# A graph layer pair and eight experts: routing ahead of normalisation, a rearranged block schedule, and the last expert's output by tiles of 98 slots

### Which function is being tuned?

```python
x = x + rgcn(rgcn_relu(layernorm(x)))        # two layers, 2500 nodes, 40000 edges sorted by dst, 8 types, D = 256
#   rgcn(h) = segment_sum((h @ W[type])[src], dst) + h @ self_w + b
h = layernorm(x)
probs = softmax(h @ gate_w + gate_b)          # 8 experts
idx = argmax(probs); prb = probs[idx]
pos = running count of idx; kept = pos < C    # C = 391 slots an expert
buf[idx, pos] = h                             # dropped where not kept
y = relu(buf @ w1[e] + b1[e]) @ w2[e] + b2[e] # FF = 1024, float32
x = x + nan_to_num(y[idx, pos] * prb * kept, 0, 1e4, -1e4)
```

### What was edited?

It has five parts.

- Six chunks a layer are fetched row by row, not five, and SyncE loads 32 indices at a time, not 8.
- `chunk_sum` has three banks, not four, and `block_sum` three, not two. A block's rows are turned and its self product made 16 to 20 chunks earlier; the GNN bias is split into two `fp32r` parts. All weight steps of the last block but one lie among the last six chunks.
- The gate multiplies the unnormalised rows as soon as a block is added; mean and deviation are applied to the eight scores, with the column sums of the gate's weights. Normalisation moves behind the choice. The batches are 6, 6, 5 and 3 blocks, not 6, 6, 4 and 4.
- `w_hi` and `w_lo` are split into tiles for the first and the second weights.
- In the last expert the second product takes the mid values as the stationary operand, so the result comes out by slots, in four tiles of 98, each scaled, repaired and sent by itself; the bias is a product with ones. The last expert but one is repaired and sent in halves.

```diff
-SUMS = 4
+SUMS = 3
-SINGLE = (62, 122, 182, 242, 302)
+SINGLE = (54, 106, 158, 210, 262, 309)
-INDICES = 8
+INDICES = 32
-BATCHES = ((0, 6), (6, 12), (12, 16), (16, 20))
+BATCHES = ((0, 6), (6, 12), (12, 17), (17, 20))
 def turn_after(b):
-    return min(b * PER_BLOCK + 8, CHUNKS - 5)
+    return max(2, b * PER_BLOCK - 8)
 def self_after(b):
-    return min(b * PER_BLOCK + 12, CHUNKS - 2)
+    return max(6, b * PER_BLOCK - 4)
 def w_steps_after(b, u):
-    first, slots = closes(b) + 2, STEPS_OF if b < NK - 2 else 8
+    first, slots = (closes(b) + 2, STEPS_OF) if b < NK - 2 else (closes(b) + 1, CHUNKS - closes(NK - 2) - 1)
...
-        block_sum = [bank[2 + i][:, 0:D] for i in range(2)]
+        row_tile = [bank[4 + j][0:SLOT_TILE, 0:D] for j in range(SLOT_TILES)]
+        block_sum = [bank[i][:, 0:D] for i in (2, 3, 7)]
...
-                nc.tensor.matmul(block_sum[b % 2], ones[0:1, 0:P], gnn_bias[:, l, :], start=False, stop=False)\
+                nc.tensor.matmul(block_sum[b % len(block_sum)], ones_r[:, :], gnn_hi[:, l, :], start=False, stop=False)
+                nc.tensor.matmul(block_sum[b % len(block_sum)], ones_r[:, :], gnn_lo[:, l, :], start=False, stop=False)\
                     .then_inc(S["self_done"], 1)
...
-            def turn_normed(k, nth=0):
-                pe.wait_ge(normed, nth * NK + k + 1)
+            def turn_x(k, nth=0):
+                pe.wait_ge(L[1]["evicted"], nth * NK + k + 1)
...
-                for b in range(NK - 2, NK):
-                    for u in range(CHUNKS, CHUNKS + 2 * PER_BLOCK):
-                        for w in w_steps_after(b, u):
-                            weight_step(S, l, b, w)
+                for w in range(W_STEPS):
+                    weight_step(S, l, NK - 1, w)
...
-                    V.tensor_tensor(lgs[0], gate_bank[:, k0:k1, :], gate_b[:, None, :].to_broadcast(wide), ALU.add)
+                    V.tensor_tensor(lgs[1], gate_sum[:, None, :].to_broadcast(wide), along(mean[1][:, k0:k1]), ALU.mult)
+                    dve.drain()
+                    V.tensor_tensor(lgs[0], gate_bank[:, k0:k1, :], lgs[1], ALU.subtract)
+                elif step == 1:
+                    dve.drain()
+                    V.tensor_tensor(lgs[0], lgs[0], along(inv_std[1][:, k0:k1]), ALU.mult)
+                    dve.drain()
+                    V.tensor_tensor(lgs[0], lgs[0], gate_b[:, None, :].to_broadcast(wide), ALU.add)
...
+            def route_all(j, nth=0):
+                k0, k1 = BATCHES[j]
+                for step in range(NORM_STEPS + CHOICE_STEPS):
+                    route(j, step, nth)
+                    if step == NORM_STEPS + 2:
+                        normalise(1, k0).then_inc(normed, 1)
+                    if step == NORM_STEPS + 8:
+                        for k in range(k0 + 1, k1):
+                            normalise(1, k).then_inc(normed, 1)
...
-            turn_back(EXPERTS // 2 - 1, 1)
+            def row_products(j, t):
+                at = slice(j * SLOT_TILE, (j + 1) * SLOT_TILE)
+                return products(row_tile[j], mid_hi[:, t, at], mid_lo[:, t, at], second_hi[:, t, :], second_lo[:, t, :],
+                                False, t == FT - 1)
+            pe.wait_ge(last_b2_in, 16)
+            for j in range(SLOT_TILES):
+                nc.tensor.matmul(row_tile[j], ones[0:1, 0:SLOT_TILE], last_b2[:, :], start=True, stop=False)
+            for t in range(FT):
+                if t % 2 == 0:
+                    pe.wait_ge(mid_split, (EXPERTS - 1) * (FT // 2) + (t // 2 + 1))
+                    pe.wait_ge(w2_split, (EXPERTS - 1) * (FT // 2) + (t // 2 + 1))
+                for j in range(2):
+                    last = row_products(j, t)
+                    if t == FT - 1:
+                        last.then_inc(row_tiles, 1)
+            for j in range(2, SLOT_TILES):
+                for t in range(FT):
+                    last = row_products(j, t)
+                last.then_inc(row_tiles, 1)
...
-            for j in range(0, SLOT_TILES, 2):
-                result(EXPERTS // 2 - 1, 1, slice(j, j + 2))
+            for j in range(SLOT_TILES):
+                result(EXPERTS // 2 - 1, 1, slice(j, j + 1))
```

More of the change, by code:

```diff
@@ L100, in finish_after, with added_after, turned_until, normalised_after @@
     return closes(b) + PER_BLOCK
+def added_after(b):
+    return finish_after(b) + 2
 def batch_at(j):
-    return finish_after(BATCHES[j][1] - 1) + 2
-def gated_at(j):
-    return batch_at(j) + 9 + BATCHES[j][1] - BATCHES[j][0]
+    return added_after(BATCHES[j][1] - 1)
 EARLY_BATCHES = range(len(BATCHES) - 1)
 LATE_BATCH = len(BATCHES) - 1
-assert all(gated_at(j) + 14 < CHUNKS for j in EARLY_BATCHES)
+assert all(batch_at(j) + 18 < CHUNKS for j in EARLY_BATCHES)
 assert all(finish_after(b) < opens(b + HELD) for b in range(NK - HELD))
+NORM_STEPS, CHOICE_STEPS = 6, 13
 def routing_chunk(j, step):
[L119 to L126, removed]
+    return batch_at(j) + (1, 1, 2, 4, 4, 5, 6, 6, 7, 9, 9, 10, 11, 12, 12, 15, 16, 16, 17)[step]
+def turned_until(chunk):
+    return (sum(turn_after(b) <= chunk for b in range(NK)), sum(added_after(k) < chunk for k in range(NK - 2)))
+def normalised_after(k):
+    j = next(j for j in EARLY_BATCHES if k < BATCHES[j][1])
+    return batch_at(j) + 13 + k - BATCHES[j][0]
 def build(nc, io, out):
@@ L168, in build @@
         gnn_bias = sb("gnn_bias", [1, 2, D])
+        gnn_hi, gnn_lo = sb("gnn_hi", [1, 2, D], R32), sb("gnn_lo", [1, 2, D], R32)
+        ones_r = sb("ones_r", [1, P], R32)
         stats = sb("stats", [P, NK, 6])
@@ L182, in build @@
         carry = sb("carry", [P, 2, EXPERTS])
+        gate_sum = sb("gate_sum", [P, EXPERTS])
+        other_table = sb("other_table", [1, 1])
         turned_rows = sb("turned_rows", [128, 2, H, P])
[L184 to L187, removed]
+        turned_x = sb("turned_x", [128, 2, H, P])
         slot_info = [sb(f"slot_info{v}", [SLOT_TILE, SLOT_TILES, 2], U32) for v in range(2)]
         w_raw = sb("w_raw", [128, FT * D * 2])
-        w_hi, w_lo = sb("w_hi", [128, FT * D * 2], R32), sb("w_lo", [128, FT * D * 2], R32)
+        w1_parts = [sb(f"w1_{part}", [128, FT * D], R32) for part in ("hi", "lo")]
+        with nc.sbuf_tensor("until_experts", [128, FT * D], F32) as until_experts:
+            pass
+        w2_parts = [sb(f"w2_{part}", [128, FT * D], R32) for part in ("hi", "lo")]
+        single = until_experts[:, 0:2 * D].rearrange("p (i d) -> p i d", i=2)
+        pass_sums = until_experts[0:WIN, 2 * D:3 * D]
+        at = 3 * D
+        single_src = until_experts[:, at:at + len(SINGLE) * INDICES].bitcast(I32)\
+            .rearrange("p (i n) -> p i n", n=INDICES)
         def in_turn(stack, name, shape, dt=F32):
@@ L221, in build @@
         y_cols = sb("y_cols", [128, H, SLOTS])
+        last_b2 = sb("last_b2", [1, D])
         y_over, y_under = (sb(name, [SLOT_TILE, SLOT_TILES, D])[:, :, :] for name in ("y_over", "y_under"))
@@ L227, in build @@
         mid_lo = sb("mid_lo", [128, FT, SLOTS], R32)
[L229 to L233, removed]
+        first_hi, first_lo = (w[:, :].rearrange("p (h f) -> p h f", h=H) for w in w1_parts)
+        second_hi, second_lo = (w[:, :].rearrange("p (t d) -> p t d", t=FT) for w in w2_parts)
         def held(b):
@@ L377, in fetch_rows @@
                 for p0 in range(0, P, INDICES):
-                    sp.load(registers, single_src[0:1, i * P + p0:i * P + p0 + INDICES])
+                    sp.load(registers, single_src[p0:p0 + 1, i, :])
                     for p, reg in enumerate(registers):
@@ L439, in _ @@
             load_ahead(EXPERTS - 1, 1)
+            sp.dma_start(last_b2[:, :], io["L0_ffn_b2"][EXPERTS - 1:EXPERTS, :]).then_inc(last_b2_in, 16)
             load_ahead(EXPERTS, 0, more=False)
@@ L511, in _ @@
                         pool.wait_ge(slots_ready, 2 * len(BATCHES))
+                        pool.wait_ge(normed, 2 * NK)
             pool.wait_ge(disp_empty, 2 * EXPERTS * 16)
@@ L517, in _ @@
                 for k in range(k0, k1):
+                    pool.wait_ge(normed, k + 1)
                     pool.indirect_dma_start(
@@ L522, in _, with send @@
             pool.wait_ge(over_out, NK * 16)
-            def send(half, v, part=None):
-                e = half * 2 + v
-                pool.wait_ge(y_result, e + 1 + (part or 0))
+            def send(half, v, results, tiles=range(SLOT_TILES)):
+                pool.wait_ge(y_result, results)
                 pool.sem_inc(L[1]["claimed"], 1)
-                for j in range(SLOT_TILES) if part is None else range(2 * part, 2 * part + 2):
+                for j in tiles:
                     pool.indirect_dma_start(
@@ L535, in _ @@
                 for v in range(2):
-                    send(half, v)
-            send(EXPERTS // 2 - 1, 0)
+                    send(half, v, half * 2 + v + 1)
             for part in range(2):
-                send(EXPERTS // 2 - 1, 1, part)
```

(144 more changed lines are left out.)

46 lines of the change are left out of this document (25 added, 21 removed).

### What does the profiler show before the change?

One profiled execution on the slowest core, in us unless ns is written; L12 is line 12 of the kernel. 1 busy time (PEld: TensorE's weight loads), 2 busy tenths in 40 slices (PEclk: granted clock), 3 DMA queues, 4 the chain that ended last, 5 costly groups with the idle time before them and its releaser, 6 DMA issues.

```text
span 1049.3 us, 20350 instructions
## 1 busy us (share of the span) xinstructions
PE 893.8 (85%) x5192; PEld 770.5 (73%) x5192; DVE 587.7 (56%) x1733; ACT 219.6 (21%) x321; POOL 652.2 (62%) x695
## 2 busy tenths in 40 slices
PE   1597997998897999788899997989999946999992
PEld 1476786887776877676786786878777745999992
DVE  6744454454543644244475665455656423789994
ACT  4001111111111212101111121012112013566561
POOL 3677777777777777277777777777777720031223
PEclk9989899898998999869899999999999966999996
DMA  8334635435436444133434435434444412645630
GB/s 263 119 108 119 188 113 154 153 112 144 117 113 223 119 115 145 37 107 113 143 109 118 144 113 148 113 113 112 117 114 116 155 40 76 199 138 167 187 93 19
DMA packets 73909, 133.66 MB, mean 127 GB/s; under 512 B 18280, under 2 KB 49034, under 8 KB 73785
## 3 DMA queue, kind: packets, MB, share of 16 engines
q0 software_dynamic: 32784, 85.78, 28.5%
q1 hardware_dynamic: 35022, 40.89, 12.5%
q10 hardware_dynamic: 5979, 5.60, 1.6%
HBM read 113.09 MB, written 22.48 MB: 129 GB/s over the span
## 4 chain that ended last, share of the span: by engine, by line
PE 47%; POOL 21%; DMA 15%; issue 13%; DVE 3%; DVEq 1%; ACT 0%; SPq 0%; POOLq 0%; ACTq 0%
POOL ring L483 20%; PE bank L780 14%; DMA ring<-table,src_rows 13%; PE bank L810 12%; PE bank L935 5%; PE bank L936 4%; PE bank L937 4%; PE bank L798 2%; PE bank L800 2%; DMA rows<-in_x 1%; DVE accum L1142 1%; PE bank L829 1%; PE bank L959 1%; PE bank L944 1%; PE bank L821 1%
## 5 line engine op out<-in xcount | busy, mean ns | idle before, releaser
L483 POOL DMA_INDIRECT ring<-table,src_rows x616 | 586.6, 952 | 215.3 <-issue 197.9
L780 PEld LDWEIGHTS bank<-hot,ring 128*128 128x128 f32 x2464 | 365.2, 203 | 168.1 <-DMA ring<-table,src_rows 124.9
L780 PE MATMUL bank<-hot,ring 128*128 128x112 f32 x2464 | 406.7, 294 | 82.2 <-DMA ring<-table,src_rows 68.0
L1142 DVE TENSOR_TENSOR accum<-bank,accum 128x224 f32 x626 | 245.1, 392 | 367.0 <-PE bank L780 334.8
L810 PE MATMUL bank<-weights,accum 128*128 128x256 f32 x1280 | 378.3, 394 | 0.1
L810 PEld LDWEIGHTS bank<-weights,accum 128*128 128x128 f32 x1280 | 209.6, 197 | 7.4 <-DVE accum L1142 0.3
L1138 DVE TENSOR_SCALAR hot<-key_iota,key 128x112 f32<-128x112 f32 x626 | 181.8, 293 | 0.1
L530 POOL DMA_INDIRECT out<-y_out,slot_info x32 | 36.0, 1125 | 136.7 <-DVE y_out L1339 129.7
L606 ACT ACTIVATE accum<-empty_rows 128x2048 f32<-128x2048 f32 x37 | 70.8, 1914 | 188.4 <-PE bank L810 180.1
L588 ACT ACTIVATE turned_rows<-bank 128x256 f32<-128x256 f32 x40 | 15.4, 384 | 221.3 <-PE bank L789 204.5
L593 ACT ACTIVATE rows<-bank 128x256 f32<-128x256 f32 x20 | 7.7, 385 | 246.6 <-PE bank L810 246.6
(11 more groups left out here) (162 smaller groups left out, 627.6 us busy)
## 6 DMA issues: line engine op xcount, KB each, us to landing
single<-table SPq DMA_DIRECT2D x1280, 1.0 KB
w_raw<-in_L_ffn_w SPq DMA_DIRECT2D x16, 1024.0 KB, 6.2
ring<-table,src_rows POOLq DMA_INDIRECT x616, 2.8
dispatched<-empty_rows SPq DMA_DIRECT2D x16, 393.5 KB
weights<-in_L_gnn_W SPq DMA_DIRECT2D x4, 1024.0 KB, 7.5
slot_rows<-dispatched SPq DMA_DIRECT2D x8, 392.0 KB
slot_res<-dispatched SPq DMA_DIRECT2D x8, 392.0 KB
table<-rows ACTq DMA_DIRECT2D x19, 128.0 KB
```

The source lines that it names most:

```text
L483: pool.indirect_dma_start(ring[:, q, :], None, table[l], bass.IndirectOffsetOnAxis(ap=src_rows[:, c:c + 1], axis=0),).then_inc(L[l]["slot" ...
L780: last = nc.tensor.matmul(chunk_sum[c % SUMS][:, h, :], rows_in[:, h * 128:(h + 1) * 128], hot[:, c % HOTS, :], start=True, stop=True)
L1142: return V.tensor_tensor(at, chunk_sum[u % SUMS].rearrange("c h (r n) -> c h r n", r=R), at, ALU.add)
```

### How long did it take before?

| | |
|---|---|
| Median of 3 runs | 1050.5 us (1049.52 to 1051.67) |
| The profiled execution | 1051.07 us, span 1049.3 us |
| TensorE busy | 893.8 us (85%) |
| GpSimd busy | 652.2 us (62%) |
| VectorE busy | 587.7 us (56%) |
| ScalarE busy | 219.6 us (21%) |
| Indirect gathers (L483) | 616, 952 ns each, and 215.3 us idle before them |
| First layer's gathers | 31.74 to 418.07 us |
| Second layer's gathers | 437.81 to 825.4 us |
| First product of the experts | 877.61 us |

### What was predicted before the run?

Bounds: the join's 616 indirect gathers at 1.25 us, the dependent chain ending each layer, and that after the last expert's second product. Gains 3.7 + 3.5 + 7.5 + 2.2 = 17 us gave 1033.5 us, range 1026 to 1041.

### Did it help?

Run time went up by 0.99%.

The changed kernel takes 1061.42 us (median of 4 runs, 1057.68 to 1064.75) against 1051.09 us before: the ratio is 1.0099, with a 95% interval of 1.0063 to 1.0135. It is slower by about 10 us, where 17 us less had been forecast.

The account below looks back on a forecast made before the run.

Parts of the forecast that it names:

- a case of 4 in 100: SyncE's single-row fetches: 67.62 us each against chunks every 65 us, sixth fetch late in both layers, 1104 us; slower 0.04.
- One gather less, 1.25 us: First layer's join: one indirect gather taken out of the queue, 1.25 us, counted within that layer's 3.7 us.
- First layer, 3.7 us: End of first layer: 16 of TensorE's 48 final weight products moved among the last six chunks, one gather less; 3.7 us gained.
- Second layer's products, 3.5 us: End of second layer: the same run of weight products, 10.39 us, shortened by the new schedule; about 3.5 us gained.
- Routing, 7.5 us: After second layer: gate products beside the statistics gain 5.5 us; three blocks for four save a 1.29 us scatter and 0.6 us counting.
- The tail, 2.2 us: After last expert's second product: four tiles repaired at about 2.15 us, one send follows; final send near 1037.6, not 1039.86: 2.2 us.

### Why was the prediction wrong?

**The cause.** The kernel became slower because SyncE's row-by-row fetches of six chunks do not fit into the first layer. In the changed kernel the sixth fetch landed 13.3 us after TensorE had come to its chunk, and the second layer began 19.4 us later than before. With the five old chunks put back and nothing else, the changed kernel took 1039.98 us instead of 1061.42; the six chunks, fetched with 32 indices at a time, put alone into the kernel before took it from 1051.49 to 1073.59 us.

**The step that failed: the fetches were taken to keep pace.** The prediction noticed that a fetch took 67.62 us and that chunks to fetch now came every 65 us, but made this a case of 4 in 100, on the idea that loading 32 indices at a time would shorten the fetch enough. It did shorten it, to about 60.8 us; but the gaps between fetches are part of the period. In the first layer SyncE also starts weight loads and clears slots there, and the first load of indices behind these took 2.1 to 5.6 us: from 39.74 us, the first fetch, to 375.27 us, the sixth, are five periods of 67.1 us, more than 65. The trace of the kernel before already had such gaps: from its first fetch to its fifth (37.91 to 324.43 us) are four periods of 71.6 us, though a fetch took 67.6; there a chunk to fetch came only every 60 chunks, which is 75 us at 1.25 us a gather. And the last chunk came after only 47 chunks, not 52, with only three chunks behind it. The forecast of that case, 1104 us, was too large by 43 us, for it let the fetch stay at 67.62 us and charged a loss in both layers. In the second layer the four last fetches followed each other without other work, 512 rows in 249.6 us or 62.4 us a chunk, and TensorE waited for none of that layer's six: all of its 42.5 us of such waits lie in the first layer. That layer's first fetch also started 1.4 us after its first gather, where in the first layer it was 7.9 us.

**"One gather less, 1.25 us": too small a gain for its price.** The gathers do run at 1.25 us each. In the first layer the last gather was issued at 416.35 us instead of 417.12, but TensorE stood still for 13.27 us, until 437.76 us, for the row-by-row chunk.

**First layer, 3.7 us: right where the fetches keep pace.** With five fetches the second layer's first gather stood at 434.52 us instead of 437.81, 3.3 us.

**Second layer's products, 3.5 us: did not come.** With five fetches there are 407.2 us from the first gather to the end of the last weight products (434.52 to 841.69), and 406.9 before (437.81 to 844.69). The run of products after the last chunk is shorter by 3.2 us, but it starts 3.5 us later behind the layer's first gather. The products taken out of it went in front of the last chunks, and there VectorE now also had the choice and normalisation of the third batch of blocks to do: in the last 20 us before the run it was busy for 12.7 us, against 9.4 before. The same move in the first layer, where TensorE was busy without a gap in the 20 us before its run, but VectorE has no routing to do, did gain its 3.3 us. That points to VectorE; no run takes its work out alone. The chain of waits with five fetches:

```profile
824.02 1.31 PE bank L848 x6
825.33 0.45 PE bank L814 x4
...
827.17 2.89 issue
...
832.07 0.17 DVE slot_to L1302
...
833.07 0.13 DVE carry L1306
...
833.52 0.41 DVE rows L1127
...
834.07 0.40 DVE accum L1215
834.52 7.17 PE bank L848 x32
```

The third batch's slots, the carry (the running counts handed to the next batch) and a normalisation stand ahead of the last chunk's addition, which releases the last products. The 2.89 us ahead of them are VectorE's own load of offsets, which it issues at 826.7 us; a wait of that length, also 2.89 us, was there before.

**Routing, 7.5 us: nearly right.** From the end of the last products to the first expert product there were 32.9 us before (844.69 to 877.61) and 26.0 us with five fetches (841.69 to 867.71): 6.9 us. One thing that the forecast left out is a table load of ScalarE, 1.28 us ahead of the square root, which now lies in the chain of waits, where none stood before; VectorE waits 1.11 us for that square root. These 6.9 us and the first layer's 3.3 are read from traces; no run puts back the old routing or the old block schedule alone.

**The tail, 2.2 us: right in mechanism, half in size.** With the tail of before put back the five-fetch kernel took 1041.08 us instead of 1039.98, and its trace gives 1.0 us. The tiles' repairs followed each other at 2.13 to 2.20 us in the changed kernel, close to the 2.15 us that had been estimated from the halves. What was left out is that repairing the expert before it in halves takes VectorE longer: 6.8 us in the changed kernel (1032.84 to 1039.62) where the whole took 5.9 us (1022.00 to 1027.91). VectorE works without a gap there with five fetches and so sets the end: 0.9 us of the gain went back. In the changed kernel itself less is left of it, since VectorE waited 0.64 us for the first tile, after a fall of TensorE's clock: 161.43 us from the first expert product to the last send, where there are 160.78 with five fetches and 161.80 with the old tail.

**The sum without the late fetches.** With five fetches the trace gives 3.3 us in the first layer, -0.3 in the second layer's products, 6.9 in the routing and 1.5 from the first expert product to the last send (160.78 us against 162.25): 11.4 us, the difference of the two spans. So the forecast of 17 us was too high by over 5 us even where the fetches keep pace, most of it the second layer's products.

### What carries over to other kernels?

When work moves to a queue that runs beside the critical path, compare its whole period, with everything else that the queue issues between, with the time between two of its deadlines; a small shortfall adds up over a layer, and a deadline just before a point that everything waits for has no slack to hide it. Judge a bundle of changes by taking the parts out one at a time: here one tuple of chunk numbers hid an 11.5 us gain behind a 21.4 us loss. And when products are moved ahead of a wait, look at what else the change puts in front of the same wait: here the move gained 3.3 us in the first layer and nothing in the second, where VectorE's routing stood ahead of the addition that releases the products.

### What did the hardware show that was not expected?

- Loading 32 indices into SyncE's registers took 2.13 us in the median (2.03 to 5.60); loading 8 took 0.79 us in the kernel before (0.69 to 3.46). The Trainium skill, "DMA: Bandwidth & Descriptors", section "Latency and other measured facts", gives a `tensor_load` a floor of about 600 ns; the loads of 8 come near it here, and those of 32 are far above it. The row issues themselves set the fetch: 128 of them at 0.415 us from start to start are 53 us of the 60.8.
- A late transfer costs TensorE more than the wait. After the 13.27 us of waiting the four chunk products took 1.20 us and the next four weight products 1.94 us, where the same groups took 0.59 and 1.04 us before the wait. The granted clock was 1.00 from 410 to 424 us, before the wait, and 0.50 from 437.7 to 440.8 us, behind it: half the clock, 1.2 in place of 2.4 GHz. The Trainium skill, "TensorE: Matmul & The Clock Gate", section "What's actually happening", says that an idle array is clocked at half; the trace agrees with it here.
- The clock also fell while TensorE was busy. In the changed kernel's tail it was granted at 0.52 from 1033.4 to 1036.9 us in the midst of back-to-back products, which then stood 0.213 us apart in place of 0.119. Before it fell, TensorE had run the bias of the last expert, eight instructions with one row of the array, for 1.96 us. With the first five of the six chunks it fell at the same place (0.53 from 1018.6 to 1022.0 us), and in both kernels VectorE then waited about 0.65 us for the first tile. With the five old chunks the same instructions were followed by a full clock, and with the old tail, which lacks them, it was full until TensorE's last products in all three traces: the kernel before, the same with six fetches, and the changed kernel with five fetches and the old tail. So two of the three traces of the new tail have this fall and none of the three of the old one; the runs do not settle what brings it about.

```profile
1030.00:1033.40 3.40, 3.40 (x22) 2.53 (x21) 3.33 (x7) 2.48 (x6) 0.00 (x0) 1.00 0.14 30
1033.40:1036.90 3.50, 3.50 (x19) 3.50 (x19) 3.28 (x8) 0.00 (x0) 0.00 (x0) 0.52 0.03 0
1036.90:1046.00 9.10, 8.79 (x74) 8.56 (x72) 7.64 (x22) 1.59 (x4) 5.58 (x6) 1.00 0.08 22
```

These are the stretches of the changed kernel's tail: the time, then busy time and instructions of TensorE, its weight loads, VectorE, ScalarE and GpSimd, then the granted clock. The third column from the right is full, half and full again while TensorE's busy time fills the stretches almost entirely.
